# Expert lists from one-hot products, transposed expert products, and context attention that projects the features

## The edit

- Lag attention: the variance and scales of the last batch are computed inside routing.
- Routing: the second weight comes in eight parts between the stores of the tiles, and the roles of Wq and Wk are exchanged. Seven parts of M are made here, nine later. The list of row numbers comes from 32 matmuls of one-hot matrices (row of a slot by tile of a slot, times the row number), accumulated in one bank. The sums with the biases stand ahead of the last of the seven parts.
- Experts: gate and up are computed transposed, with weights stationary and 128 rows moving, in two banks; the hidden rows need no turn.
- Context attention: M is applied to the features in place of x, so the features are split and x is not; the batches are written out in place of a loop; gathers, loads and additions have a new order.

```diff
                     scales_after.on_pool(pool, before2[1])
                 if due is not None:
...
+
+    def variance(self, dve, X, b, n=None):
...
+            sp.dma_start(b_raw[:, 0, :], bk).then_inc(s["b_in"], 16)
+            sp.dma_start(b_raw[:, 1, :], bq).then_inc(s["b_in"], 16)
+            def load_part(k):
+                sp.dma_start(W[1][:, k, :], Wk[k * P:(k + 1) * P, :]).then_inc(s["wk_in"], 16)
+            load_part(0)
             for t in range(TILES):
-                if t == TILES // 2:
-                    sp.dma_start(W[1][:], Wq.rearrange("(k p) n -> p k n", p=P)).then_inc(s["wq_in"], 16)
                 sp.wait_ge(s["xn_ready"], t + 1)
                 sp.dma_start(normal[t * P:(t + 1) * P, :], xn[:, t % RING, :]).then_inc(stored[t % RING], 16)
+                if t % 2 == 1 and t // 2 + 1 < KD:
+                    load_part(t // 2 + 1)
...
+            pool.iota(token[:], pattern=[[P, TILES]], base=0, channel_multiplier=1,
+                      allow_small_or_imprecise_dtypes=True).then_inc(s["consts"], 1)
+            pool.iota(count_i[:], pattern=[[1, P]], base=0, channel_multiplier=0,
+                      allow_small_or_imprecise_dtypes=True).then_inc(s["consts"], 1)
+            norm.prepare(pool)
+            norm.on_pool(pool, B - 1, 0)
 
         @block.scalar
...
+                    act.wait_ge(norm.ready, 1)
                 act.activation(xn[:, t % RING, :], X[:, t, :], ACT.Identity, scale=norm.scale[:, t:t + 1],
                                bias=norm.shift[:, t:t + 1]).then_inc(s["xn_ready"], 1)
...
+                    act.wait_ge(s["key_sum"], 1)
+                    for c in (0, 2):
+                        act.activation(key_bias[:, :, c], key_sum[:], ACT.Copy).then_inc(s["key_hi"], 1)
                 act.wait_ge(s["m_pe"], n + 1)
                 act.activation(merged_part(M32, n), bank[n % 4][:], ACT.Copy).then_inc(s["m_out"], 1)
-            act.wait_ge(s["key_sum"], 1)
-            for c in (0, 2):
...
@@ -870,13 +887,26 @@
             link(dve.tensor_copy(slots[:], slot_f[:]))
 
             flat = slots[:].rearrange("p t k -> p (t k)")
-            link(dve.tensor_scalar(place[:], flat, P - 1, None, ALU.bitwise_and))
-            link(dve.tensor_scalar(place_tile[:], flat, 7, None, ALU.logical_shift_right))
-            link(dve.tensor_scalar(place[:], place[:], ROW_TILES, None, ALU.mult))
-            dve.tensor_tensor(place[:], place[:], place_tile[:], ALU.add).then_inc(s["placed"], 1)
-            dve.wait_ge(s["wq_in"], 16)
+            dve.tensor_scalar(part_u[:, 0, :], flat, P - 1, None, ALU.bitwise_and)
+            link(dve.tensor_scalar(part_u[:, 1, :], flat, 7, None, ALU.logical_shift_right))
+            link(dve.tensor_copy(part[:], part_u[:]))
+            dve.wait_ge(s["consts"], 5)
+            PAIRS = 2 * TILES
+            link(dve.tensor_tensor(tile_hot, count_i[:, 0:ROW_TILES].unsqueeze(1).broadcast_to([P, PAIRS, ROW_TILES]),
+                                   part[:, 1, :].unsqueeze(2).broadcast_to([P, PAIRS, ROW_TILES]), ALU.is_equal))
+            by_token = tile_hot.rearrange("p (t k) c -> p t (k c)", k=2)
+            dve.tensor_tensor(by_token, by_token, token[:].unsqueeze(2).broadcast_to([P, TILES, 2 * ROW_TILES]), ALU.mult).then_inc(s["hot"], 1)
+            for i in range(RING):
+                dve.wait_ge(stored[i], 16 * (TILES // RING))
+            for g in range(2):
+                some = slice(g * TILES, (g + 1) * TILES)
+                dve.tensor_tensor(row_hot[:, some, :], count_i[:].unsqueeze(1).broadcast_to([P, TILES, P]),
+                                  part[:, 0, some].unsqueeze(2).broadcast_to([P, TILES, P]), ALU.is_equal).then_inc(s["hot"], 1)
+            dve.wait_ge(s["wk_in"], 16 * KD)
             for k in range(KD):
                 weigh(1, k)
+            dve.wait_ge(s["list_pe"], 1)
+            dve.tensor_copy(listed[:], bank[4][:, 0:ROW_TILES])
             dve.wait_ge(s["columns"], 1)
             dve.tensor_copy(shift[:], bank[7][:, 0:KD])
...
+            def lists():
+                for i in range(2 * TILES):
+                    pe.wait_ge(s["hot"], 2 + i // TILES)
+                    m = pe.matmul(bank[4][:, 0:ROW_TILES], row_hot[:, i, :], tile_hot[:, i, :], start=(i == 0), stop=(i == 2 * TILES - 1))
+                m.then_inc(s["list_pe"], 1)
...
-            pe.wait_ge(s["wq_in"], 16)
+            pe.wait_ge(s["wk_in"], 16 * KD)
             for n in range(EARLY):
                 if n == SUMS_AT:
                     sums()
+                if n == LIST_AT:
+                    lists()
+                if n == EARLY - 1:
+                    columns()
                 at_least(pe, s["m_out"], n - 3)
                 merged_product(pe, bank[n % 4][:], W, n).then_inc(s["m_pe"], 1)
-            pe.wait_ge(s["by_bias"], 2 * KD)
...
-        silu_then_turned = sb("silu_then_turned", [P, P])
-        sg, hT = silu_then_turned[:, 0:INTER], silu_then_turned[0:INTER, :]
-        hid = sb("hid", [P, INTER])
+        sg = sb("sg", [INTER, P])
+        hT = sb("hT", [INTER, P])
...
@@ -1002,11 +1038,6 @@
             pool.wait_ge(s["one"], 1)
             pool.affine_select(out=ident[:], in_=ident[:], compare_op=ALU.is_equal, fill=0.0, base=0,
                                pattern=[[-1, P]], channel_multiplier=1).then_inc(s["consts"], 1)
-
-            for t in range(TILES):
-                for k in range(2):
-                    pool.indirect_dma_start(out=token_of, out_offset=bass.IndirectOffsetOnAxis(ap=place[:, 2 * t + k:2 * t + k + 1], axis=0),
-                                            in_=token[:, t:t + 1], in_offset=None).then_inc(s["scattered"], 16)
 
...
-                act.wait_ge(s["gu_done"], g + 1)
-                act.activation(sg, bank[0][:, 0:INTER], ACT.Silu).then_inc(s["silu_done"], 1)
+                act.wait_ge(s["gate_done"], g + 1)
+                act.activation(sg[:], bank[0][0:INTER, 0:P], ACT.Silu).then_inc(s["silu_done"], 1)
                 rows_out(g + 1)
-                act.wait_ge(s["h_turned"], g + 1)
-                act.activation(hT, bank[1][0:INTER, 0:P], ACT.Copy).then_inc(s["hT_ready"], 1)
...
-                dve.tensor_tensor(hid[:], sg, bank[0][:, INTER:UP_COLS], ALU.mult).then_inc(s["hid_done"], 1)
+                dve.wait_ge(s["up_done"], g + 1)
+                dve.tensor_tensor(hT[:], sg[:], bank[1][0:INTER, 0:P], ALU.mult).then_inc(s["hT_ready"], 1)
...
-                    for k in range(KD):
-                        if k == 4:
-                            pe.wait_ge(s["xT_dve"], g + 1)
-                        m = pe.matmul(bank[0][:, 0:UP_COLS], xT[:, k, :], gu[:, slot, k * UP_COLS:(k + 1) * UP_COLS], start=(k == 0), stop=(k == KD - 1))
-                        if k == KD // 2 - 1:
-                            m.then_inc(s["gu_half"], 1)
-                    m.then_inc(s["gu_done"], 1)
+                    for half, done in enumerate(("gate_done", "up_done")):
+                        for k in range(KD):
+                            if half == 0 and k == 4:
+                                pe.wait_ge(s["xT_dve"], g + 1)
+                            at = k * UP_COLS + half * INTER
+                            m = pe.matmul(bank[half][0:INTER, 0:P], gu[:, slot, at:at + INTER], xT[:, k, :], start=(k == 0), stop=(k == KD - 1))
+                            if half == 1 and k == KD // 2 - 1:
+                                m.then_inc(s["up_half"], 1)
+                        m.then_inc(s[done], 1)
                     turn(g + 1)
-                    pe.wait_ge(s["hid_done"], g + 1)
-                    pe.transpose(bank[1][0:INTER, 0:P], hid[:], ident[:]).then_inc(s["h_turned"], 1)
                     pe.wait_ge(s["hT_ready"], g + 1)
...
-        A = sb("A", [P, AHEAD, L])
-        fT = sb("fT", [P, KD, L])
+        xT = sb("xT", [P, KD, L])
+        G = sb("G", [P, KD, L])
+        fT_high = sb("fT_high", [P, KD, L], F32R)
+        at_low = -(-nc.sbuf_base // 32) * 32
+        fT_low = sb("fT_low", [P, KD, L], F32R)
+        fT = nc.alloc_sbuf_tensor_at("xa_fT", [P, KD, L], F32, offset=at_low)
+        fT_parts = [fT_high, fT_low]
...
+            for b in range(B):
+                if b == 1:
                     for i in range(2):
                         pool.dma_start(ffn.held[i][:].rearrange("p (k n) -> p k n", k=KD),
                                        ffn.weights[i].rearrange("(k p) n -> p k n", p=P)).then_inc(ffn.weights_in, 16)
-                if two:
-                    gather(b + 2, 0)
-                    gather(b + 2, 1)
-                if more:
+                if b + 1 < B:
                     norm.on_pool(pool, b + 1)
-                if two:
-                    gather(b + 2, 2)
-                if before:
-                    after.on_pool(pool, b - 1)
-                if two:
-                    gather(b + 2, 3)
-            batches(pool, step)
+                for i in range(4):
+                    if b + 2 < B:
```

(180 more changed lines are left out.)

310 lines of the change are left out of this document (132 added, 178 removed).

## The computation

```python
x = x + tanh(g_xattn[0]) * autocorrelation(layernorm(x), ctx, ctx)       # 8 heads, lags by FFT
# experts: 16, two for each row, 112 hidden columns
vals, idx = top_k(softmax(h @ gate_w.T), 2); vals = vals / sum(vals)
out = einsum('bei,hei,be->bh', silu(h @ g.T) * (h @ u.T), d, w)
x = x + tanh(g_ffn[0]) * out
# context attention
Q = h @ Wq.T + bq;  K = ctx @ Wk.T + bk
x = x + tanh(g_xattn[1]) * softmax(Q @ K.T / sqrt(1024)) @ ctx
x = x + tanh(g_ffn[1]) * quantised_swiglu(layernorm(x))
```

## Where the time went without the edit

| what | value |
|---|---|
| median of 3 runs | 1470.27 us |
| the profiled execution, its own time | 1470.33 us |
| its span | 1468.6 us |
| mean granted TensorE clock over the span | 0.949 of full |
| TensorE busy, VectorE, ScalarE, GpSimd | 86%, 52%, 37%, 43% |
| granted clock 470 to 480, 480 to 490, 490 to 510, 520 to 540 us | 1.00, 0.62, 0.50, 1.00 |
| moved by DMA 470 to 490 us | 357 to 380 GB/s |
| TensorE waits for the sums of the biases, then their columns' products | 1.48 us, then 5.00 and 0.56 us |
| GpSimd's 32 scattered transfers, last seen | 588.56 us |
| TensorE idle among the merged products at 587 to 593 us, releaser "issue" | 5.0 us |
| one tile of the experts, start to start (871.48 to 877.85) | 6.37 us |
| in it: turns begin, turn of the hidden rows begins, down product begins | 874.51, 875.39, 876.02 us |
| weight loads of the gate and up products (line 1132), mean | 190 ns |
| list of events at the start of context attention: block begins, M rounded by ScalarE (8 parts), first batch normalised | 902.05, 902.07 to 909.75, 936.43 us |
| TensorE busy 1000 to 1240 us | 100% |

### One profiled run, no edit

How to read it: one execution, slowest core, us unless ns; L and a number is a source line. 1 busy time by engine, 2 the same in 40 slices (tenths; PEclk the granted TensorE clock), 3 DMA queues, 4 the chain that set the end, 5 groups by cost and what they waited for, 6 DMA issues and landing times. The chain is left out here.

```text
span 1468.6 us, 20091 instructions
## 1 busy us (share of the span) xinstructions
PE 1265.6 (86%) x5843; PEld 851.6 (58%) x5849; DVE 761.1 (52%) x1981; ACT 549.1 (37%) x936; POOL 629.8 (43%) x990
## 2 busy tenths in 40 slices
PE   3899999999966899899999994499999999838876
PEld 1444545454526844357776772388888888624443
DVE  2878888888753460013333333544345432138995
ACT  2544444444305200024444444132222222148884
POOL 4767777776540007112122123742333210047885
PEclk9999999999978599999999997699999999979999
DMA  5212124102005303127778855363233221121111
GB/s 186 87 58 63 51 84 164 38 15 101 1 0 199 149 11 103 29 69 262 257 229 257 264 194 186 88 157 115 87 114 100 89 68 34 53 65 44 57 49 80
DMA packets 53669, 156.28 MB, mean 106 GB/s; under 512 B 7152, under 2 KB 17392, under 8 KB 53488
## 3 DMA queue, kind: packets, MB, share of 16 engines
q1 hardware_dynamic: 39328, 113.65, 22.1%
q0 software_dynamic: 14288, 41.97, 10.1%
HBM read 113.09 MB, written 45.66 MB: 108 GB/s over the span
## 5 line engine op out<-in xcount | busy, mean ns | idle before, releaser
L44 PE MATMUL xa_bank<-xa_xT_hi,M_hi 128*128 128x256 f32 x512 | 154.0, 301 | 0.0
L46 PE MATMUL xa_bank<-xa_xT_hi,M_lo 128*128 128x256 f32 x512 | 145.0, 283 | 0.0
L45 PE MATMUL xa_bank<-xa_xT_lo,M_hi 128*128 128x256 f32 x512 | 144.8, 283 | 0.0
L52 PE MATMUL la_bank<-la_osum,la_tab 128*128 128x512 f32 x256 | 121.0, 617 | 15.9 <-POOL la_osum L297 14.7
L1132 PEld LDWEIGHTS ex_bank<-ex_gu,ex_xT 128*128 128x128 f32 x624 | 116.8, 190 | 21.1 <-issue 20.0
L1132 PE MATMUL ex_bank<-ex_gu,ex_xT 128*128 128x224 f32 x624 | 124.9, 353 | 0.8 <-ACT ex_xT L1057 0.8
L297 POOL TENSOR_TENSOR la_osum<-la_oprod 128x512 f32<-128x512 f32 x64 | 80.1, 1273 | 96.2 <-DVE la_oprod L476 96.2
L1325 ACT ACTIVATE xa_A<-xa_bank,shift 128x256 f32<-128x256 f32 x64 | 30.4, 475 | 210.2 <-PE xa_bank L46 210.2
L1020 POOL TENSOR_TENSOR ex_current<-ex_listed,ex_nought 128x1 int32<-128x1 int32 x42 | 8.0, 190 | 229.8 <-DVE Wq L1090 226.8
L44 PEld LDWEIGHTS xa_bank<-xa_xT_hi,M_hi 128*128 128x128 f32 x512 | 98.2, 192 | 2.8 <-issue 1.7
L45 PEld LDWEIGHTS xa_bank<-xa_xT_lo,M_hi 128*128 128x128 f32 x512 | 98.0, 191 | 2.5 <-issue 1.7
(11 more groups left out here) (274 smaller groups left out, 2872.9 us busy)
## 6 DMA issues: line engine op xcount, KB each, us to landing
produced<-Wq SPq DMA_DIRECT2D x39, 512.0 KB
ex_gu<-in_gate_up SPq DMA_DIRECT2D x16, 896.0 KB, 6.6
X<-in_x SPq DMA_DIRECT2D x8, 1024.0 KB, 7.5
la_v_raw<-in_ctx SPq DMA_DIRECT2D x16, 512.0 KB
produced<-la_zeros SPq DMA_DIRECT2D x16, 512.0 KB, 5.1
normal<-rt_xn SPq DMA_DIRECT2D x16, 512.0 KB, 3.6
xa_fT<-in_ctx_T SPq DMA_DIRECT2D x8, 1024.0 KB, 5.5
xa_f<-in_ctx SPq DMA_DIRECT2D x8, 1024.0 KB, 5.6
```

The source lines that it names most:

```text
L44: pe.matmul(out, a[0], b[0], start=first, stop=False)
L45: pe.matmul(out, a[0], b[1], start=False, stop=False)
L46: return pe.matmul(out, a[1], b[0], start=False, stop=last)
L52: return pe.matmul(out, a, b, start=first, stop=last)
```

## Forecast, written ahead of the run

The prediction took TensorE to bound the stages touched wherever it isn't waiting. Its terms, 6 + 14 + 5 + 4 + 20 - 3 = 46 us gained, gave about 1424 us, range 1403 to 1446.

## Timing with the edit

New time over old: 0.9639, so faster.

The changed kernel takes 1417.47 us (median of 4 runs, 1415.16 to 1419.29) against 1470.7 us before (4 runs). The ratio is 0.9639, 95% interval 0.9616 to 0.9662: 53 us faster. The spans of the two profiled executions differ by 1468.6 - 1417.6 = 51.0 us.

The account below looks back on a forecast made before the run.

Parts of the forecast that it names:

- six terms: Whole kernel: 6 lag attention's tail, 14 routing, 5 merged products and list, 4 experts' tiles, 20 context attention's start, minus 3 steady batches.
- Start of context attention: Context attention: TensorE starts on features, needing no gather, at about 917 instead of 938: 20 us gained.
- Routing: Routing: loading the 4 MB weight in eight parts between stores spares TensorE's wait and slow stretch: 12 to 16 us.
- Tail of lag attention: Lag attention's end: last variance and its links, moved behind the barrier, run beside routing's first turns: 6 us gained.
- Merged products and list: Routing to experts: list products add 5 to 6 us, the vanished scatter repays nothing, about 10 come back: net 5 gained.
- The 10 us: Merged products: column sums hidden among products and a quiet stage border give back about 10 us.
- Experts' tiles: Experts, 39 tiles: narrower passes, no turn of hidden rows; between 6 us gained and 20 lost, likeliest 4 gained.
- the bounds read from the turns: Experts' tile: eight turns of 128 columns took 1.04 us with tail, 0.88 without, so 32 passes take 3.5 to 4.2.
- The strongest way to the other side: Experts' tiles: passes no faster than the 0.19 us mean weight load cost 2.4 us more a tile, 95 over all.
- The 1517 us: Whole kernel: time forecast if the experts' narrower passes go no faster than the mean weight load; slower overall: 0.04.
- Steady batches of context attention: Context attention: same products, expected unchanged, with 0 to 5 us of new waits for loaded features; 3 us lost in the sum.

## Review

### Why the prediction was right

I forecast 1424 us, range 1403 to 1446; it came out at 1417.5. The main cause of the gain is waiting that TensorE no longer does, with the slow clock behind it: 20.2 us at the start of context attention, and 14.7 us in routing before the first merged product (merged products make M, the product of the two weights). These are 35 of the 51.0 us between the spans. Two of the six terms came near their measured size by luck: the one for merged products and list, and the one for the experts' tiles.

- **Start of context attention, forecast 20 us.** The argument was that M times the features needs no gathered rows, and only rounding and splitting hold it. TensorE's wait went from 40.70 to 21.00 us, and from the stage's first load to its first product 15.6 us pass in place of 35.8. When TensorE was made to wait for the first batch's gathered rows, it began 13.1 us later and the kernel took 12.5 us more, 1430.0 us. One thing was left out of the argument: VectorE waits 1.31 us for a gathered row, and adds it in 1.28 us, before it splits the features.
- **Routing, forecast 14 us.** The argument was that a 4 MB load ahead of the stores held up ScalarE's buffers, and that TensorE then ran slowly. 14.7 us were gained. With the load put back in one piece alone, the kernel took 1436.9 us, 19 us more: TensorE waited 5.39 us and ran at a granted clock of 0.50 from 480 to 510 us, and the first merged product began 15.9 us later. The mechanism was right and the size of the term too. The Trainium skill, "DMA: Bandwidth & Descriptors", "Queues, rings and completion order", says that each DMA engine takes the descriptors of a ring in their order; the trace of that run agrees, ScalarE waited 7.50 us for a store issued behind the load.
- **Tail of lag attention, forecast 6 us.** 7.0 us. The last addition of lag attention ends at the same time in both kernels (444.31 and 444.21), and routing's first load follows it after 7.9 us before and 1.1 us after; what stood between is the last variance, now behind the barrier. No run puts it back alone.
- **Merged products and list, forecast 5 us net.** 4.5 us between the first merged product and the experts' first turn, but the near match is luck: all three parts of it were off, and the misses cancelled. The forecast was 5 to 6 us for the list's products, nothing for the scatter that they replace, and about 10 us given back by hidden column sums and a quiet stage border. **The 10 us were mis-sized.** With the scatter put back and the list's products left out, so that in this stretch only this part differs from the kernel before, it took 129.65 us against 132.86: 3.2 us. The list's 64 passes took 7.1 us: 0.11 us each, although they move only 52 columns. The Trainium skill, "TensorE: Matmul & The Clock Gate", "LDWEIGHTS (loading the stationary operand)", has a weight load take as many ns as it has columns over 1.2; for 128 columns that gives an estimate of 107 ns, so 6.8 us for 64, and this trace agrees. The 32 passes with one moving column each in the same stage took 0.109 us each, so the number of moving columns isn't what binds. In the experts' tiles passes with 112 weight columns took 0.112 us, though, where the same rule gives an estimate of 93 ns, so these rows don't show the load to be the whole of it. The forecast also had it that leaving out the scattered transfers repays nothing, because GpSimd did them under the products. **That step failed.** With the scatter put back alone, TensorE idled 5.3 us among the merged products, the granted clock fell to 0.66 in the stretch behind, and from the experts' block's first product to its first turn 70.9 us passed in place of 62.9. With only 8 of the 32 transfers it idled not at all, and the same stretch took 62.95 us again. So the scatter cost 8 us of TensorE's time without its name in any wait, and the one-hot products cost 7: making the list by one-hot products comes out even (1419.8 us with the scatter, 1417.5 without, intervals overlapping). The sum of what was measured, 3.2 + 8 - 7, is near the 4.5. The kernel before had the sign of it: 5.0 us of idle time with releaser "issue" at 587 to 593 us, just where the last transfers were sent.
- **Experts' tiles, forecast 4 us.** 3.2 us for the stage, and again partly luck. A pass of 128 columns took 0.112 us, inside the bounds read from the turns, and the tile went from 6.37 to 6.17 us. Of 39 times 0.2 = 7.8 us, most was given back, as eight tiles were 6.6 to 7.7 us long. With the products alone put back as they were, the stage took 1.1 us more (256.9 against 255.8), where the kernel before took 3.2 us more. So the traces give 1.1 us to the new products; where the other 2.1 come from stays open. The time of that run, 1422.6 us, has an interval that overlaps with the changed kernel's. The strongest way to the other side, passes no faster than the mean weight load of 0.19 us, did not occur: in the changed kernel a weight load lasts 0.177 us in the mean (140.3 us for 1248), yet a pass begins every 0.112 us, so the length of one load is no bound on their rate:

```profile
L1163 PEld LDWEIGHTS ex_bank<-ex_xT,ex_gu 128*112 128x112 f32 x1248 | 140.3, 177 | 25.2 <-issue 24.3
```

The 1517 us that the forecast gave for this case doesn't add up either: 2.4 us more for each of 39 tiles, in place of the 4 us gained, gives about 1523.
- **Steady batches of context attention, forecast 3 us lost.** None lost: from TensorE's start to the quantised layer are 356.5 us before (937.81 to 1294.3) and 354.8 us after. The feature loads came in time. This, the tail's extra 1 us and the medians, which differ by 2 us more than the spans, make up most of the 7 us by which the forecast was too slow.

The whole stage of context attention as one stretch of the changed kernel (columns: length, then busy time of TensorE, its weight loads, VectorE, ScalarE and GpSimd, the granted clock, the share of the DMA engines, GB/s):

```profile
872.00:1243.00 371.00, 340.09 (x2240) 289.48 (x2240) 170.17 (x303) 100.17 (x173) 100.96 (x294) 0.96 0.33 100
```

TensorE is busy 340.09 of 371 us. The kernel before had 340.82 us of TensorE in a stage 392 us long: the same work, in less time.

### What to carry to other kernels

When a stage opens with a long wait of the bounding engine, look for an operand order that lets it begin on data which is ready; here the number of products stayed the same (2240 passes in the stage in both kernels). Then look at the order of the engines that prepare this data, which can still tie it to what isn't ready. Split a large load that shares a queue with stores that free buffers, and count for the wait also the slow clock behind it, here 30 us at 0.50 after 5.39 us of idling. Read idle time whose releaser is "issue" against what the other engines and queues do at that moment; work that seems hidden on another engine can be charged there. And check each part of a sum by a run of its own: two of the terms here were right in size and wrong in what they were made of.

### What the hardware showed that I had not expected

- Many small transfers held up TensorE, which waited for no semaphore. With 32 scattered transfers of 128 row numbers each, it idled 5.3 us in three steps of 1.1 to 2.2 us, the second and third behind a single matmul each, 39 us into the block, as the last of the transfers were sent. With 8 it idled not at all. The profile calls it issue and shows no cause. The Trainium skill, "Runtime: NRT & Kernel Launch", "Instruction fetch mechanics", says that each sequencer streams its instructions by DMA in blocks of 16 KiB, at a cost that is mostly hidden. The trace of the run with 32 transfers agrees on the size: its packets of the instruction queue next to this stretch have 16,384 bytes. But none of them lies between 551.8 and 604.2 us, and the idle time lies at 586.4 to 593.3, so a fetch waiting behind the small transfers isn't what this trace shows. Nor were many bytes under way: from 586.3 to 588.5 us, around the first wait, DMA moved 1 GB/s. By what way the transfers hold TensorE up stays open.
- The granted clock fell without a wait. The last logits of routing move 16 columns for each weight load, with no turns between (34 in 5.18 us), and the merged product behind them took 8.98 us (488.51 to 497.49), where the next three took 6.9 each. Behind the 34 products of one column at 539.84 to 543.55, the next merged product took 8.81 us. Each costs about 2 us. The stretches of the changed kernel, TensorE busy in all of them, have the clock at 0.79, 0.87 and 0.83:

```profile
480.00:490.00 10.00, 10.00 (x74) 9.32 (x74) 5.03 (x16) 1.20 (x2) 0.00 (x0) 0.79 0.14 58
490.00:500.00 10.00, 10.00 (x23) 4.62 (x22) 5.72 (x51) 0.81 (x2) 0.00 (x0) 0.87 0.01 2
...
540.00:550.00 10.00, 10.00 (x45) 6.32 (x45) 0.48 (x4) 0.91 (x3) 0.00 (x0) 0.83 0.00 0
```
